# Single staging and input buffers, an interleaved tile head and more work on GpSimd in an eight-core transformer layer

## The chip, the cores and the metric

The kernel runs on the 8 cores of one Trainium2 chip. Each core does one batch row of the input by itself and sends nothing to the others. The metric is the device time of the slowest core, in microseconds. TensorE is called PE, VectorE DVE, ScalarE ACT, GpSimd POOL and SyncE SP in the rows of the profile.

## What is computed

The layer takes x of 4096 rows by 1024 features per core. Cut to what matters (every `_layernorm`, `_ln` and `_rmsnorm` is over the 1024 features):

```python
h = _layernorm(x) * (1 + ca) + sa
x = x + ga * attn(h)          # retention block and gated MLP
h = _layernorm(x) * (1 + cb) + sb
x = x + gb * ffn(h)           # 16x16 head attention per token, and 8 dense experts
# attn: xn = _ln(h); q, k, v = xn@wq, xn@wk, xn@wv       (16 heads of 64)
#       ret = (q k^T * hd**-0.5 * Dmat) v                 Dmat[n,m] = gamma_h**(n-m), n >= m
#       gn = (ret - mean) / sqrt(var + eps) * gn_w + gn_b (mean, var over the 64 of a head)
#       y = h + (silu(xn@wg) * gn) @ wo
#       return y + (silu(u) * g) @ w_out,  u, g = split(_ln(y) @ w_in)
# ffn:  n1 = _rmsnorm(h); q = n1@Wq; k, v = split(n1@Wdown@Wup)
#       att[t,h,g] = softmax_g(q[t,h].k[t,g] / 8);  o[t,h] = sum_g att[t,h,g] v[t,g]
#       y = h + o@Wo;  n2 = _rmsnorm(y)
#       return y + sum_e softmax(n2@Wg)_e * (n2 @ We[e])
```

## The kernel before

The kernel has five stages, each a block of its own; every engine reaches the end of one before any starts the next. Between p1 to p4 the activations go through HBM. Each engine works through its own instructions in program order. A helper keeps for each named tile or PSUM bank its last writer and its readers, and puts the waits before an instruction; every operation also waits for the one before it on its own engine, and every DMA for the one before it on the same semaphore.

**Setup** (L406 to L636) loads constants and weights, works out the modulation vectors and the correction rows, and turns two weight sets to bf16 by way of SBUF: eight strips of w_out (704 KB each as bf16) and eight experts (2 MB each). GpSimd's queue loads a piece with a cast into a staging tile, SP's queue writes it to HBM (`woutbf_s`, `webf_s`). There are two staging tiles, `stage` and `stageB`, taken in turn; a load waits for the spill before last. The first spills stand on SP behind two stores of correction rows.

**p1** (L670 to L1218) is the retention block, in 16 tiles of 256 tokens. For a tile there are: `head1` (loads x, transposes it on PE into banks 2 and 3, ACT copies it to `x_fm`, ACT squares it, DVE casts it to `x_bf`, PE makes the statistics); `headB_gen` (the normalization's coefficients, some 29 operations on [128,1] for each half of the tile, most on DVE, four on ACT, then the normalized tile on DVE); `headB2` (24 DVE operations that make h from `x_fm` and banks 3 and 5); `tail1` (the projections q, k, v and the gate, evacuated by ACT from two banks in turn, and the transposes of k); `tailD` (eight retention steps `retp`, for two halves of the tile and four groups of four heads); `gn1` (the group norm, for each half); and `tailE` (transposes, the output projection, DVE adds h, SP stores `xb1`).

A `retp` is a chain: PE k q, DVE multiplies by the decay matrix (`spt`, L1014), DVE multiplies q by decay powers (`qt_bf`, L1020), PE times v (L1026), ACT copies it (`intr`, L1034), PE times the running state (L1038), DVE adds both (`rettm`, L1048), PE makes the state's update (L1056), DVE updates the state `G` (L1064) and copies it as bf16 to `Gb` (L1070).

The loop at L1192 goes, for tile t: head1(t+1), tailD(t-1), then tail1(t) into which a generator is fed, four steps behind each evacuation. The generator is the group norm of t-1 (both halves), and behind it headB of t+1. Then tailE(t-1) and headB2(t+1). The group norm's second half overwrites the same tile name as the first: its Square on ACT (L1082) waits for the first half's last operation (L1128).

**p2** (L1247 to L1462) is the gated MLP; the change doesn't touch it.

**p3** (L1499 to L1826) is the per-token attention, 16 tiles of 256 tokens, everything wide on DVE and GpSimd. `att_b` does half a tile. First the 16 products q times k_g (L1726), on DVE for even g and on GpSimd for odd, each reduced on DVE (L1731). Then the softmax. Then 16 products of the weights with v_g (L1766, the first of an engine L1758), each added to a running sum (L1773): groups 0 to 8 on DVE into `av3`, 9 to 15 on GpSimd into `av3g`. DVE adds the two sums (L1775). The order is head3(t), proj3(t,0), att_b(t-1,1), proj3(t,1), tail3(t-1), att_b(t,0). `head3` is again a chain of small DVE and ACT operations on `tmT`.

**p4** (L1865 to L2113) is the mixture of experts, 8 tiles of 512 tokens. A tile loads x1 and xf1 (2 MB each, SP), makes the statistics and the gates, multiplies through the eight experts into all eight PSUM banks, and DVE combines; PE transposes the result by way of banks 4 and 5, ACT evacuates, SP stores 4 pieces. The two inputs have two buffers each, by the tile's parity.

Of the kernel before, what the change touches and what calls it, by code (L numbers as in the profile page):

```python
# [102 lines left out]
class Ctx:  # L103
# [101 lines left out]
def build(nc, phases=4):
# [198 lines left out]
    stageB = sb("stageB", [128, NCH * D], BF16, st)  # L404

    def setup(c):  # L406
# [201 lines left out]
        spill_seen = {}  # L608
        for i8 in range(NCH + 8):
            stg = stage if i8 % 2 == 0 else stageB  # L610
            wsp = [spill_seen[i8 - 2]] if i8 - 2 in spill_seen else []
            if i8 < NCH:
                op("gpsimd", lambda e, n=i8, stg=stg: e.dma_start(
                    out=stg[:, 0:NPC * 128].rearrange("p (c n) -> p c n", n=128),
                    in_=woutp_h[:, 128 * n:128 * (n + 1)].rearrange(
                        "(c p) n -> p c n", p=128)),
                    waits=wsp, incs=[(S["dgp"], 16)])
                op("sync", lambda e, n=i8, stg=stg: e.dma_start(
                   out=woutbf_s[n], in_=stg[:, 0:NPC * 128]),
                   waits=[(S["dgp"], S["dgp"].c)], incs=[(sds, 16)])  # L620
            else:
                op("gpsimd", lambda e, x=i8 - NCH, stg=stg: e.dma_start(
                    out=stg[:].rearrange("p (c n) -> p c n", n=D),
                    in_=fWe_h[x].rearrange("(c p) n -> p c n", p=128)),
                    waits=wsp, incs=[(S["dgp"], 16)])
                op("sync", lambda e, x=i8 - NCH, stg=stg: e.dma_start(
                   out=webf_s[x], in_=stg[:]),
                   waits=[(S["dgp"], S["dgp"].c)], incs=[(sds, 16)])
            spill_seen[i8] = (sds, sds.c)
# [40 lines left out]
    def p1(c):  # L670
# [51 lines left out]
        def head1(t):  # L722
            hv, xtv, rows1c, reps1c, hk, xtk, rwk, rpk = pbuf(t)
            for b in range(2):
# [26 lines left out]
            for b in range(2):
# [249 lines left out]
        def retp(b, jp):  # L1001
# [18 lines left out]
            V(lambda e, b=b, j0=j0: e.tensor_tensor(  # L1020
# [49 lines left out]
            V(lambda e, j0=j0: e.tensor_copy(  # L1070
# [4 lines left out]
        def gn1(b):  # L1075
# [32 lines left out]
            V(lambda e, rb_=rb_, gtmp=gtmp: e.tensor_tensor(  # L1108
# [80 lines left out]
        head1(0)  # L1189
# [675 lines left out]
    def p4(c):  # L1865
# [8 lines left out]
            "so4": "BK4", "so5": "BK5"}  # L1874
# [28 lines left out]
        for t in range(min(NTILES or NT4, NT4)):  # L1903
            x14c = x14 if t % 2 == 0 else x14B
            xf14c = xf14 if t % 2 == 0 else xf14B
            xk4 = "x14_%d" % (t % 2)
            xfk4 = "xf14_%d" % (t % 2)
            xf4 = xf14c[:].rearrange("p (f c t) -> p f c t", c=NCH, t=TT)
            x14v = x14c[:].rearrange("p (f c t) -> p f c t", c=NCH, t=TT)
            op("sync", lambda e, t=t, x14c=x14c: e.dma_start(  # L1910
                out=x14c[:].rearrange("p (f n) -> p f n", f=2),
                in_=x1_s[2 * t:2 * t + 2].rearrange("f p n -> p f n")),
                waits=c.dep_waits((), (xk4,)), incs=[(sdh, 16)])
# [206 lines left out]
```

How the kernel before makes its waits and increments, by code:

```python
    def op(self, engine, emit, waits=(), incs=(), reads=(), writes=(), mark=None):  # L138
        if self.section is not None and self.section in SKIP:
            return
        if engine == "tensor":
            waits = list(waits) + [(s, s.c) for s in self.auto_tensor]
        is_dma = any(nn >= 16 for (_, nn) in incs)
        if is_dma:
            waits = list(waits) + [(s, s.c) for (s, _) in incs]
        ss = self.self_sems.get(engine)
        if ss is not None and not is_dma:
            waits = list(waits) + [(ss, ss.c)]
            if not any(s is ss for (s, _) in incs):
                incs = list(incs) + [(ss, 1)]
        waits = list(waits) + self.dep_waits(reads, writes)
        if engine == self.eng_name:
            for (s, v) in waits:
                if v > 0 and self._lastw.get(id(s), -1) < v:
                    self.eng.wait_ge(s.h, v)
                    self._lastw[id(s)] = v
            ins = emit(self.eng)
            for (s, nn) in incs:
                ins = ins.then_inc(s.h, nn)
        for (s, nn) in incs:
            s.c += nn
        if reads or writes:
            if mark is None:
                mark = ss if ss is not None else (incs[-1][0] if incs else None)
            self.register(reads, writes, mark)
```

## Time and profile before

| what | us |
|---|---|
| median of 2 runs | 9881.77 (9823.03 to 9940.5) |
| profiled execution, its own time | 9903.03 |
| its span on the slowest core, 2 | 9901.5 |
| spans of the 8 cores | 9779.7 to 9901.5 |
| DVE busy | 4622.5 (47%) |
| PE busy | 4077.7 (41%) |
| POOL busy | 1970.8 (20%) |
| ACT busy | 1185.6 (12%) |

No engine is busy for half of the span, so the shares say little: what a stage is limited by has to be read from its own waits. Setup lasts to 614.5 us of the span, p1 to about 2720, p2 to about 4510, p3 to about 7937, and p4 from there to the end.

### The profile page before, as it was taken

Reading aid. Unit: us, or ns where it says so; the run is one execution under the profiler, and the core shown is the slowest. Engines: PE = TensorE matmul, PEld = TensorE weight load, DVE = VectorE, ACT = ScalarE, POOL = GpSimd, SP = SyncE. Lnnn points to the kernel's source line nnn. Section 1 sums busy time; section 2 is a strip of 40 time slices with the busy share of each in tenths; the row PEclk is TensorE's granted clock in tenths of the full one; section 3 lists DMA queues with packets and bytes.
Section 4 is the critical chain, followed back from the end, with each engine's and each line's share of the span. In section 5 each row is a group of like instructions: output and inputs, shape, how many; then the busy total and the mean of one; then the engine's idle time right before and its main releaser. Section 6 shows DMA issues by size and latency. Waiting matters only on the chain. (4 is left out here: it accounts for less than half of the span.)

```text
span 9901.5 us, 76409 instructions; the slowest of 8 cores (9779.7 to 9901.5 us)
## 1 busy us (share of the span) xinstructions
PE 4077.7 (41%) x21492; PEld 2112.9 (21%) x21732; DVE 4622.5 (47%) x7456; ACT 1185.6 (12%) x2333; POOL 1970.8 (20%) x854
## 2 busy tenths in 40 slices
PE   4325555555556556661211111111111055566666
PEld 4213333333322222220001000001000022222222
DVE  0025455554412122215887887887887822222222
ACT  0012222222211111110000000000000000000000
POOL 0000000000000000002565554565554600000000
PEclk9756666666678778885555555555555577766666
DMA  5550000000032211122000000000000022222221
GB/s 134 108 121 22 18 26 26 26 26 26 14 69 73 67 50 49 49 65 48 9 9 17 9 9 9 9 9 17 9 9 9 4 109 103 108 94 94 94 85 68
DMA packets 153931, 470.09 MB, mean 47 GB/s; under 512 B 36953, under 2 KB 86233, under 8 KB 130993
## 3 DMA queue, kind: packets, MB, share of 16 engines
q0 software_dynamic: 62752, 237.45, 8.8%
q1 hardware_dynamic: 85970, 218.30, 6.3%
q10 hardware_dynamic: 4800, 9.44, 0.3%
q8 instruction: 189, 3.10, 0.1%
q14 instruction: 220, 1.80, 0.1%
HBM read 408.73 MB, written 107.22 MB: 52 GB/s over the span
## 5 line engine op out<-in xcount | busy, mean ns | idle before, releaser
L2027 PE MATMUL pb<-he_bf,we_sb 128*128 128x512 bf16 x4008 | 992.0, 414 | 50.5 <-DVE he_bf L2012 44.9
L1766 DVE TENSOR_TENSOR prod<-attw,kvtm 128x1024 bf16<-128x1024 bf16 x256 | 747.0, 2918 | 28.5 <-DVE av L1773 2.3
L1773 DVE TENSOR_TENSOR av<-av,prod 128x1024 f32<-128x1024 f32 x256 | 662.0, 2586 | 26.7
L1398 PE MATMUL pb<-xt,winp_sb 128*128 128x512 bf16 x2752 | 619.5, 386 | 111.9 <-DVE xt L1389 106.8
L1773 POOL TENSOR_TENSOR av3g<-av3g,prod3g 128x1024 f32<-128x1024 f32 x192 | 559.1, 2912 | 28.1 <-POOL prod3g L1766 0.9
L1726 POOL TENSOR_TENSOR prod3g<-qtm,kvtm 128x1024 bf16<-128x1024 bf16 x128 | 340.8, 2662 | 1114.0 <-DVE att L1731 1069.6
L2027 PEld LDWEIGHTS pb<-he_bf,we_sb 128*128 128x128 bf16 x4096 | 427.0, 104 | 615.2 <-issue 390.0
L2012 DVE TENSOR_TENSOR he_bf<-min_bf,gb 128x512 bf16<-128x512 bf16 x512 | 217.7, 425 | 701.2 <-PE pb L2027 552.5
L1766 POOL TENSOR_TENSOR prod3g<-attw,kvtm 128x1024 bf16<-128x1024 bf16 x192 | 522.5, 2721 | 27.8 <-POOL av3g L1773 0.4
L1701 PE MATMUL pb<-fWu_sb,z_bf 64*128 64x512 bf16 x128 | 61.4, 480 | 920.8 <-ACT kvtm L1711 679.1
L1280 POOL DMA_DIRECT2D winp_sb<-winp x1 | 0.9, 876 | 2134.3 <-POOLq L1220 2134.3
L1431 PE MATMUL pb<-s_bf,woutb 128*128 128x512 bf16 x1384 | 349.0, 412 | 146.0 <-DVE hm L1435 99.1
L2019 POOL DMA_DIRECT2D we_sb<-webf_s x56 | 29.6, 529 | 1754.6 <-PE pb L2027 1754.6
L1398 PEld LDWEIGHTS pb<-xt,winp_sb 128*128 128x128 bf16 x2816 | 277.9, 99 | 456.8 <-issue 136.6
L1418 POOL DMA_DIRECT2D woutb<-woutbf_s x64 | 33.8, 529 | 1711.2 <-PE pb L1431 1491.0
L1626 PE MATMUL pb<-identf,tmS 128*8 128x128 f32 x32 | 11.9, 372 | 873.1 <-DVE tmS L1624 873.1
L1408 DVE SCALAR_TENSOR_TENSOR s_bf<-pb,v_cuv,su_bf 128x512 bf16<-128x512 f32 x176 | 132.1, 751 | 504.4 <-PE pb L1398 475.8
L1726 POOL TENSOR_TENSOR prod3gb<-qtm,kvtm 128x1024 bf16<-128x1024 bf16 x128 | 343.7, 2685 | 91.0 <-DVE att L1731 86.4
L1441 DVE SCALAR_TENSOR_TENSOR x1c<-hm,v_ga,xfc 128x512 f32<-128x512 f32 x64 | 48.1, 752 | 485.1 <-DMA xfc<-xfm_s 483.2
L1674 PE MATMUL pb<-fWq_sb,hn_bf 128*128 128x512 bf16 x480 | 149.1, 465 | 294.4 <-DVE hn_bf L1663 293.0
L1564 PE MATMUL pb<-v_svB,x_bf 128*128 128x4 bf16 x256 | 11.6, 168 | 563.3 <-ACT x_bf L1561 563.3
L735 PE MATMUL pb<-identf,x_tm 128*128 128x128 f32 x128 | 40.0, 434 | 433.9 <-DMA x_tm<-x 334.1
(436 smaller groups left out, 7571.3 us busy)
## 6 DMA issues: line engine op xcount, KB each, us to landing
we_sb<-webf_s POOLq DMA_DIRECT2D x64, 2048.0 KB, 8.3
woutb<-woutbf_s POOLq DMA_DIRECT2D x64, 704.0 KB, 4.9
xfm_s<-x_fm SPq DMA_DIRECT2D x16, 1024.0 KB, 3.8
xb_s<-xb1t SPq DMA_DIRECT2D x16, 1024.0 KB, 4.8
xb<-xb_s SPq DMA_DIRECT2D x16, 1024.0 KB
xfc<-xfm_s SPq DMA_DIRECT2D x128, 128.0 KB
x_s<-x1c SPq DMA_DIRECT2D x128, 128.0 KB, 2.2
x<-x_s SPq DMA_DIRECT2D x16, 1024.0 KB, 6.8
```

Source lines behind the costliest of these rows:

```text
L735: mmg([(lambda e, j=2 * jp + q, pbx=pbx, q=q, xbuf=xbuf: e.transpose(pbx[:, 128 * q:128 * (q + 1)], xbuf[:, 128 * j:128 * (j + 1)], P["ide ...
L1398: mmg([(lambda e, j=j, ug=ug, kc=kc, bank=bank: e.matmul(bank[:, 0:TT2], winv[:, kc, 256 * j + 128 * ug:256 * j + 128 * (ug + 1)], xt2v[:, ...
L1408: V(lambda e, j=j: e.scalar_tensor_tensor(out=sv3[:, j, :], in0=pb[1][:, 0:TT2], scalar=P["cuv"][:, 2 * j + 1:2 * j + 2], in1=su_bf[:], op ...
L1431: mmg([(lambda e, j=j, wb_=wb_, bank=bank: e.matmul(bank[:, 0:TT2], wb_[:, 128 * j:128 * (j + 1)], sv3[:, j, :], start=(j == 0), stop=(j = ...
L1441: V(lambda e, oc=oc, xfc=xfc, x1c=x1c: e.scalar_tensor_tensor(out=x1c[:], in0=hm2[:], scalar=fm("ga")[:, oc:oc + 1], in1=xfc[:], op0=ALU.m ...
L1674: mmg([(lambda e, b=b, hf=hf, kc=kc, bank=bank: e.matmul(bank[:, 0:512], hnv[:, kc, 128 * b:128 * (b + 1)], wqv[:, kc, 512 * hf:512 * (hf ...
L1701: mmg([(lambda e, b=b, hf=hf, q2=q2, bank=bank: e.matmul(bank[:, 0:512], z_bf[:, 128 * b:128 * (b + 1)], fWu_sb[:, 1024 * hf + 512 * q2:10 ...
L1726: eng0(lambda e, g=g, qb=qb, kvb=kvb, pr0=pr0: e.tensor_tensor(out=pr0[:].rearrange("p (h d) -> p h d", d=HD), in0=qb, in1=kvb[:, 128 * g: ...
L1766: eng(lambda e, g=g, kvb=kvb, pr=pr: e.tensor_tensor(out=pr[:].rearrange("p (h d) -> p h d", d=HD), in0=attw[:].rearrange("p (h g) -> p h ...
L1773: eng(lambda e, pr=pr, acc=acc: e.tensor_add(out=acc[:], in0=acc[:], in1=pr[:]), rd=(pk, ak), wr=(ak,))
L2012: V(lambda e, x=e_, kc=kc, hev=hev: e.tensor_tensor(out=hev[:, kc, :].rearrange("p (f t) -> p f t", t=TT), in0=mvk[:, kc, :, :], in1=gbv[: ...
L2027: hev=hev: e.matmul(pb[oc][:, 0:512], wevv[:, kc, 128 * oc:128 * (oc + 1)], hev[:, kc, :], start=(x == 0 and kc == 0), stop=(x == 7 and kc ...
```

## The change

It does seven things, spread over four stages.

- Setup: one staging tile, `stage`, for all 16 pieces. Each load waits for all spills that stand before it (`w(sds)`, which counts the two stores of correction rows too).
- p1: `head1` becomes a generator of 25 steps. `tailD` takes it, and does five steps after each of its eight retp; what is left comes before tail1. The first tile's head is run through at once, as before.
- p1: in retp the multiply that makes `qt_bf` and the copy to `Gb` go from DVE to GpSimd (`G1`).
- p1: in the group norm the five 1024-wide operations (L1108, L1114, L1120, L1124, L1128) go from DVE to GpSimd.
- p3: DVE takes the groups 0 to 6 of the weighted sum and GpSimd 7 to 15.
- p4: one buffer for each of the two inputs; the loads wait for the readers in the tile before.
- p4: the output transposes go by way of banks 2 and 3, and the bank table knows them there.

The diff, cut to its core (`...` marks what is left out):

```diff
-        spill_seen = {}
-        for i8 in range(NCH + 8):
-            stg = stage if i8 % 2 == 0 else stageB
-            wsp = [spill_seen[i8 - 2]] if i8 - 2 in spill_seen else []
...
+        for n8 in range(NCH):
+            op("gpsimd", lambda e, n=n8: e.dma_start(
+                out=stage[:, 0:NPC * 128].rearrange("p (c n) -> p c n", n=128),
+                in_=woutp_h[:, 128 * n:128 * (n + 1)].rearrange("(c p) n -> p c n", p=128)),
+                waits=[w(sds)], incs=[(S["dgp"], 16)])
+            op("sync", lambda e, n=n8: e.dma_start(out=woutbf_s[n], in_=stage[:, 0:NPC * 128]),
+               waits=[(S["dgp"], S["dgp"].c)], incs=[(sds, 16)])
...
-        def head1(t):
+        def head1_gen(t):
...
-            V(lambda e, b=b, j0=j0: e.tensor_tensor(
+            G1(lambda e, b=b, j0=j0: e.tensor_tensor(
                 out=qt_bf[:].rearrange("p (c t) -> p c t", t=128),
...
-            V(lambda e, j0=j0: e.tensor_copy(
+            G1(lambda e, j0=j0: e.tensor_copy(
                 out=P["Gb"][:, 64 * j0:64 * (j0 + 2)],
...
-            V(lambda e, rb_=rb_, gtmp=gtmp: e.tensor_tensor(
+            G1(lambda e, rb_=rb_, gtmp=gtmp: e.tensor_tensor(
                 out=gtmp[:].rearrange("p (h d) -> p h d", d=HD),
                 in0=rb_.rearrange("p (h d) -> p h d", d=HD),
                 in1=gn16[:, 64:80].unsqueeze(2).broadcast_to([128, 16, HD]),
...
-        def tailD(t):
+        def tailD(t, gA=None):
             for b in range(2):
                 for jp in range(4):
                     retp(b, jp)
+                    if gA is not None:
+                        for _ in range(5):
+                            next(gA, None)
...
-            if t + 1 < NT1:
-                head1(t + 1)
+            gA = head1_gen(t + 1) if t + 1 < NT1 else None
             if t > 0:
-                tailD(t - 1)
+                tailD(t - 1, gA)
+            if gA is not None:
+                for _ in gA:
+                    pass
...
-                eng = V if g < 9 else G_
-                pr = prod3 if g < 9 else prod3g
+                eng = V if g < 7 else G_
+                pr = prod3 if g < 7 else prod3g
...
-            "so4": "BK4", "so5": "BK5"}
+            "so2": "BK2", "so3": "BK3"}
...
-            x14c = x14 if t % 2 == 0 else x14B
-            xf14c = xf14 if t % 2 == 0 else xf14B
...
+            op("sync", lambda e, t=t: e.dma_start(
+                out=x14[:].rearrange("p (f n) -> p f n", f=2),
                 in_=x1_s[2 * t:2 * t + 2].rearrange("f p n -> p f n")),
-                waits=c.dep_waits((), (xk4,)), incs=[(sdh, 16)])
+                waits=c.dep_waits((), ("x14",)), incs=[(sdh, 16)])
...
-                    pbx = pb[4] if jq == 0 else pb[5]
+                    pbx = pb[2] if jq == 0 else pb[3]
```

## Rows read from the trace of the kernel before

**Rows 1.** Windows p1, p3: start:end, us, busy (count) by engine, clock, DMA

```profile
614.50:2720.00 2105.50, 1108.92 (x7952) 692.11 (x7984) 1036.37 (x2869) 519.38 (x1105) 0.00 (x0) 0.68 0.07 25
...
4510.00:7937.00 3427.00, 540.22 (x2896) 269.01 (x2928) 2738.23 (x2691) 285.85 (x529) 1864.38 (x676) 0.55 0.04 12
```

**Rows 2.** Setup: a spill's issue, DMA issues (to landing), SP's waits (total, times, longest)

```profile
381.10 0.32 SPq L618 DMA_DIRECT2D woutbf_s<-stage  x1
...
stageB<-woutp POOLq DMA_DIRECT2D x4, 704.0 KB, 8.0
...
w_wk<-wk POOLq DMA_DIRECT2D x1, 2048.0 KB, 15.5
...
SPq L155 <- DMA webf_s<-stageB: 6.0, 1, 6.0
...
SPq L155 <- DMA woutbf_s<-stage: 3.5, 1, 3.5
```

**Rows 3.** A tile's start in p1: windows as in rows 1, timeline (start, us)

```profile
1626.90:1639.90 13.00, 1.60 (x6) 0.87 (x6) 10.54 (x24) 0.56 (x2) 0.00 (x0) 0.57 0.48 161
1639.90:1648.00 8.10, 5.03 (x48) 2.77 (x46) 1.23 (x1) 4.41 (x8) 0.00 (x0) 0.50 0.32 132
...
1640.78 2.70 PE L735 MATMUL pb<-identf,x_sq 128*128 128x128 f32 x8
```

**Rows 4.** Timeline: a retp step, this tile's group norm, the last tile

```profile
1654.24 0.32 PE L1056 MATMUL pb<-vtm,ktm 128*64 128x64 bf16 x4
...
1655.71 0.66 DVE L1064 SCALAR_TENSOR_TENSOR v_G<-v_G,sb_GBLKc,pb 128x64 f32<-128x64 f32 x2 [0.17 <-DVE rettm L1048]
...
1656.88 0.42 DVE L1014 TENSOR_TENSOR spt<-pb,sb_DTc 128x256 bf16<-128x256 f32 x1 [0.17 <-DVE v_Gb L1070]
...
1658.46 0.29 PE L1038 MATMUL pb<-v_Gb,qt_bf 64*128 64x64 bf16 x4
...
1659.23 0.29 DVE L1048 TENSOR_TENSOR rettm<-intr,pb 128x128 bf16<-128x128 bf16 x1 [0.94 <-ACT intr L1034]
...
1683.80 1.22 DVE L1078 TENSOR_REDUCE gn<-rettm 128x16 f32<-128x1024 bf16 x1
...
2534.74 182.63 SPq L1170 DMA_DIRECT2D xb_s<-xb1t  x3
...
2583.62 1.22 DVE L1078 TENSOR_REDUCE gn<-rettm 128x16 f32<-128x1024 bf16 x1
```

**Rows 5.** Timeline: the group norm and headB in that tile's tail1

```profile
1689.77 1.23 DVE L1108 TENSOR_TENSOR wointm<-rettm,gn 128x1024 bf16<-128x1024 bf16 x1
...
1694.81 1.06 ACT L1082 ACTIVATE wointm<-rettm 128x1024 bf16<-128x1024 bf16 x1 [4.07 <-DVE wointm L1128]
...
1704.32 0.16 DVE L774 TENSOR_SCALAR tmT<-pb 128x1 f32<-128x1 f32 x1
...
1710.33 0.16 DVE L844 SCALAR_TENSOR_TENSOR tmT<-tmT 128x1 f32<-128x1 f32 x1
```

**Rows 6.** Timeline of p3: GpSimd alone, then both engines in the weighted sum

```profile
4587.70 2.12 POOL L1726 TENSOR_TENSOR prod3gb<-qtm,kvtm 128x1024 bf16<-128x1024 bf16 x1
...
5612.81 2.72 POOL L1766 TENSOR_TENSOR prod3g<-attw,kvtm 128x1024 bf16<-128x1024 bf16 x1
5615.67 2.92 POOL L1773 TENSOR_TENSOR av3g<-av3g,prod3g 128x1024 f32<-128x1024 f32 x1
5618.85 2.79 POOL L1726 TENSOR_TENSOR prod3g<-qtm,kvtm 128x1024 bf16<-128x1024 bf16 x1 [0.27 <-POOL av3g L1773]
...
5613.85 2.76 DVE L1773 TENSOR_TENSOR av<-av,prod 128x1024 f32<-128x1024 f32 x1
...
5627.28 1.23 DVE L1775 TENSOR_TENSOR aotm<-av,av3g 128x1024 bf16<-128x1024 f32 x1 [0.17 <-DVE av L1773]
```

**Rows 7.** Timeline of p4, SP's queue, at the end of the first tile

```profile
8165.14 15.63 SPq L2057 DMA_DIRECT2D out<-outtm  x4
8180.88 0.38 SPq L1910 DMA_DIRECT2D x14B<-x_s  x1
```

More of the change, by code:

```diff
@@ L606, in setup @@
         V(lambda e: e.memset(P["Gb"][:], 0.0))
-        spill_seen = {}
-        for i8 in range(NCH + 8):
-            stg = stage if i8 % 2 == 0 else stageB
-            wsp = [spill_seen[i8 - 2]] if i8 - 2 in spill_seen else []
[L612 to L629, printed above, removed]
+        for n8 in range(NCH):
[5 more added lines that the diff above has]
+               waits=[(S["dgp"], S["dgp"].c)], incs=[(sds, 16)])
+        for ee in range(8):
+            op("gpsimd", lambda e, x=ee: e.dma_start(
+                out=stage[:].rearrange("p (c n) -> p c n", n=D), in_=fWe_h[x].rearrange("(c p) n -> p c n", p=128)),
+                waits=[w(sds)], incs=[(S["dgp"], 16)])
+            op("sync", lambda e, x=ee: e.dma_start(out=webf_s[x], in_=stage[:]),
+               waits=[(S["dgp"], S["dgp"].c)], incs=[(sds, 16)])
         op("sync", lambda e: e.nop(), waits=[w(sds), w(sdh), (S["dhw"], S["dhw"].c)])
@@ L762, in head1 @@
                     rd=("xsq",), wr=("st2_%d" % b,))
+                yield
         def headB_gen(t):
@@ L1188, in p1 @@
         NT1 = NTILES or NT
-        head1(0)
+        for _ in head1_gen(0):
+            pass
         for _ in headB_gen(0):
@@ L1888, in p4 @@
         NT4 = T // TT4
+        xf4 = xf14[:].rearrange("p (f c t) -> p f c t", c=NCH, t=TT)
         xq4 = xfsq[:].rearrange("p (c t) -> p c t", t=TT)
+        x14v = x14[:].rearrange("p (f c t) -> p f c t", c=NCH, t=TT)
         mvk = min_bf[:].rearrange("p (f c t) -> p c f t", c=NCH, t=TT)
@@ L1903, in p4 @@
         for t in range(min(NTILES or NT4, NT4)):
-            x14c = x14 if t % 2 == 0 else x14B
-            xf14c = xf14 if t % 2 == 0 else xf14B
[L1906 to L1911, printed above, removed]
+            op("sync", lambda e, t=t: e.dma_start(
+                out=x14[:].rearrange("p (f n) -> p f n", f=2),
                 in_=x1_s[2 * t:2 * t + 2].rearrange("f p n -> p f n")),
-                waits=c.dep_waits((), (xk4,)), incs=[(sdh, 16)])
-            c.register((), (xk4,), sdh)
-            op("sync", lambda e, t=t, xf14c=xf14c: e.dma_start(
-                out=xf14c[:].rearrange("p (f n) -> p f n", f=2),
+                waits=c.dep_waits((), ("x14",)), incs=[(sdh, 16)])
+            c.register((), ("x14",), sdh)
+            op("sync", lambda e, t=t: e.dma_start(
+                out=xf14[:].rearrange("p (f n) -> p f n", f=2),
                 in_=xf1_s[2 * t:2 * t + 2].rearrange("f p n -> p f n")),
-                waits=c.dep_waits((), (xfk4,)), incs=[(sdh, 16)])
-            c.register((), (xfk4,), sdh)
+                waits=c.dep_waits((), ("xf14",)), incs=[(sdh, 16)])
+            c.register((), ("xf14",), sdh)
             for f in range(2):
-                A_(lambda e, f=f, xf14c=xf14c: e.activation(
-                    out=xfsq[:], in_=xf14c[:, f * NCH * TT:(f + 1) * NCH * TT],
-                    func=AF.Square), rd=(xfk4,), wr=("xfsq",))
+                A_(lambda e, f=f: e.activation(
+                    out=xfsq[:], in_=xf14[:, f * NCH * TT:(f + 1) * NCH * TT],
+                    func=AF.Square), rd=("xf14",), wr=("xfsq",))
                 for b in range(2):
```

39 lines of the change are left out of this document (22 added, 17 removed).

## The prediction

> **What bounds the kernel now.** I read the windows by stage first. The reader is to see that no engine bounds the whole: the setup waits for transfers, the attention stage (p1, L648 to L1218) keeps each engine about half busy or less, and in p3 VectorE is busy 2738 of 3427 us with GpSimd beside it [rows 1]. So the change is worth what it does to chains inside a stage, and it touches four stages. In each I looked, in the timeline, for the wait that ends last. In the setup it is transfers, load after load, up to the first load of p1 [rows 2]. In p1 a tile takes some 130 us (2105 for 16, [rows 1]) and is a string of chains, each bound by waits between engines [rows 3 to 5]. In p3 VectorE's and GpSimd's products take turns [rows 6]. In p4 the next tile's loads are issued behind the output stores [rows 7].
>
> **Setup, one staging buffer.** Now load i+1 runs beside spill i. Afterwards every load waits for all spills before it, the first one too: it waits for the two correction stores on SP, which end just before the first spill at 381.1. From there all sixteen pairs are serial. A 704 KB load lands in 8.0 us and its spill in 3.5; a 2 MB load (the one of wk had the queues nearly to itself) in 15.5, its spill alone in 6.0 [rows 2]. Eight pairs of 11.5 and eight of 21.5 are 264 us; now 381.1 to 614.5 is 233 us [rows 1, 2]. That is +31, and with a few tenths for each of 32 hand-overs I take **+36**. Bounds: +10, if loads alone are faster than these rows, which partly overlapped, and +45.
>
> **p1, head1 spread over tailD.** Today head1(t+1) stands ahead of the eight retp steps in every queue. Its transposes cannot start until headB2 has read x_fm (VectorE, to 1639.9), and then VectorE does one instruction in 8.1 us [rows 3]. The last iteration, which has no head1, shows what that is worth: from the xb1 store to the first gn reduce it takes 2583.6 - 2534.7 = 48.9 us, where the tile of rows 3 takes 1683.8 - 1626.9 = 56.9 [rows 3, 4]. So at most 8.0 us a tile go. The order of SP's transfers does not change: x is loaded behind the same xb1 store. What comes back: the x_bf cast, 1.23 us [rows 3], now stands in VectorE's retp chain; and the five steps put behind a retp delay the next retp's first matmuls. VectorE needs those, without the Gb copy, 1.8 us after this retp's last PE work (1656.4 after 1654.6, [rows 4]), and two pairs of transposes are about 1.3 us of PE (eight take 2.70, [rows 3]); the two groups with more cost some tenths each. I take 8.0 - 1.3 - 1.2 = 5.5 us, in 14 tiles (the first has no tailD, the last no head1): **-77**. Bounds 0 and -112.
>
> **p1, two small operations to GpSimd.** In a retp, VectorE's G ends at 1656.37 and the next spt starts at 1656.88, 0.17 after the Gb copy between them [rows 4]. Without the copy spt can start 0.17 after G: 0.34 less, 128 times, **-43**. The qt multiply brings nothing: it lies in the gap in which VectorE waits for ACT (rettm at 1659.23). But GpSimd now runs Gb(k), then qt(k+1), and the matmul on qt, now at 1658.46 and then at 1658.1, waits for both: 1.7 us after G, with some 0.3 more before it decides [rows 4]. No row has so small an operation on GpSimd. By proportion to the 1024-wide row of 2.12 us [rows 6] they take 0.27 and 0.53, and 0.8 with hand-overs of 0.3 fits. If each had the whole 2.12 as a fixed cost, 4.5 us would meet 2.0: +2.5 a retp. I take proportion, since they are 4 and 8 times narrower.
>
> **p1, the group norm's five wide operations to GpSimd.** On VectorE they run from 1689.77 until ACT is released at 1694.81, 5.0 us [rows 5]. On GpSimd an un-held 1024-wide product took 2.12 us, with 0.14 between two [rows 6]: 5 x 2.12 + 4 x 0.14 = 11.2, so +6.2 for each half tile. (Bounds by rows: 1.98 without the wait, 2.92 with one, so +5.5 to +10.) In the first half ACT's Square of the second half waits for the last of them (now 4.07 us at 1694.81), and behind that Square in ACT's queue stand the evacuations that free PE's two banks. In the second half VectorE no longer does the five and goes on to headB's [128,1] arithmetic after 0.9 us more than today (1705.2 for 1704.32). There it meets GpSimd, at work from 1705.3 to 1716.5. In p3 a VectorE operation with two SBUF inputs does not run beside a GpSimd one: L1773 takes 2.76 us beside one, where the sum L1775, as wide, takes 1.23 alone, and it ends 1.98 before the GpSimd operation beside it does [rows 6]. If that goes for [128,1] as well, about one such operation gets through per GpSimd operation, and L844 ends with GpSimd's last, plus 0.6 to 2.4 us for what is left: 1717.1 to 1718.9 instead of 1710.5. ACT's L848, right behind it, holds the k evacuations and with them PE. So +6.6 to +8.4, I take 7.4, in 15 tiles: **+111**. Where the hold spares small operations it is 0.9 x 15 = +14. The last tile's two halves lie open: **+13**.
>
> GpSimd being slow at this is what the Trainium skill says as well, "GPSIMD Engine Reference", section on engine selection: elementwise work on a tile belongs on VectorE, GpSimd being some 2 times slower with two inputs. Its section on performance gives 4497 ns for 2048 fp32 elements; half of that, 2.25 as an estimate, for the 2.12 here would make the total about 15 us more. No run here shows that width.
>
> **p3, seven groups on VectorE and nine on GpSimd.** In lockstep a pair costs both engines the same 5.9 us. VectorE would be done with group 6 at 5616.61, GpSimd with its seventh at 5618.59 [rows 6]. Two more groups un-held are 4 x 2.12 + 4 x 0.14 = 9.0: the last sum starts at 5627.8, today 5627.28. Today GpSimd fills that time with the next products (5618.85), which hold VectorE's last groups; so the rebalancing only trades. +0.5 x 31: **+15** (at 1.98 it is 0; the last one, with no such products today, +3). The next products then run after the sum, 4.5 us. Ahead of tail3 VectorE idles there; ahead of head3 it starts on tmT arithmetic at once, and if that is held its operations with two SBUF inputs wait for the end of the second product, or of each of the two in turn: 1.6 to 3.0 us in 15 places, **+35**, or 0.
>
> **p4, single buffers and other banks.** x14B is loaded at 8180.88, right after the four output stores, since SP runs in order [rows 7]; the second buffer never prefetched. Its readers are done before the stores are issued. The output transposes on banks 2 and 3 end before the next tile's statistics, which wait for that load. **0**.
>
> **Sum.** 36 - 77 - 43 + 111 + 13 + 15 + 3 + 35 = +93. The profiled execution took 9903.0 (span 9901.5), so 9996; it stands 21 above the median of the runs, 9881.8, and against that it is **9975 us**, +0.9%. Its own range, with hold and small-op prices a little off: 9920 to 10040.
>
> **Rivals.**
> - *Small operations are not held.* GpSimd and VectorE overlap in headB and head3: +14 for +111 and 0 for +35, a sum of -39, so 9843. For it: no row has a [128,1] operation beside a GpSimd one. Against: each product of p3 was held whole. A rule bears on it, in the Trainium skill, "GPSIMD Engine Reference", section "Key points": the SBUF interfaces are shared, with contention for VectorE instructions with two SBUF inputs, and no width is named. By that rule the forecast's case holds; rows 6 agree for 1024 elements, nothing shows it for one.
> - *Interleaving gives back what it saves*: each retp is stretched by the transposes and casts put into it. For it: PE has only some tenths to spare between two retps. Then -77 is 0 and the time is 10052.
> - *Slower by over 2%: GpSimd's fixed cost in retp.* Place: the matmul on qt. Gb and qt free of charge up to 2.0 us together; each us beyond that costs 128. The forecast crosses +198 at 0.8 us beyond, that is at 1.3 us each, hand-overs aside; at 2.12 each it is +2.5 x 128 = +320, so 10295. For it: no small row. Against: proportion.
> - *Faster by over 2%* would need more than every gain at its bound (-112 - 43 with no cost but the setup's is -119); I keep a little for what no row shows, such as PE's clock, which was granted at 0.50 (its lower level, 1.2 GHz) while head1 ran [rows 3].
>
> **How the numbers follow.** Chances: forecast 0.50, not held 0.20, gives back 0.13, fixed cost 0.10 (a small part of it under 2%), others 0.07. The range 9830 to 10090 takes in the first three and their scatter of some 30 us, and leaves out about 0.18. Two per cent (198 us) is about what a measurement can tell here, the two runs of before being 1.2% apart. Faster 0.04, within 0.84, slower 0.12.
>
> **What would show it.** Setup: p1's first x load near 650. Tile period in p1 about as before with retp at about 4.1 us and the wait before ACT's second Square near 10 us; headB operations with two SBUF inputs of 0.16 us now up to 2 us long. If those stay 0.16, the second case is right. In p3 the sum's start unchanged within 0.5 us, head3 some 2 us longer. In p4 nothing moves. Wrong at the root would be a retp of over 5 us, or x14 loads that come later than the stores.

## The result and the profile after

The change makes the kernel slower by about one per cent: the ratio of its time to that of the kernel before is **1.0105, 95% interval 1.0065 to 1.0145**. Over all runs the median is 10028.2 us against 9965.6 and the lowest 9907.5 against 9823.0, a difference of 84.5. The forecast was +93 us, +0.9%. Some executions of either kernel have PE at a lower granted clock on some cores; the ratio is of the runs without that, and as the profiled execution of after had it in p1, p2 and p4, stages are compared by the shortest of the eight cores (setup, which differs from core to core, by their median).

A stage is counted from SP's first load of it to SP's first load of the next (x in p1, `brow` in p2, `corr_fbq` in p3, `xf` in p4):

| stage | before | after | difference | forecast |
|---|---|---|---|---|
| setup | 612.7 | 661.8 | +49 | +36 |
| p1 | 2104.9 | 2125.9 | +21 | +4 |
| p3 | 3434.2 | 3453.7 | +20 | +53 |
| p4 | 1860.7 | 1860.8 | 0 | 0 |
| sum | | | +90 | +93 |

The sum is nearly the forecast's, and no line of it but the last is. That is what the experiments below take apart.

Setup of after, core 2, SP's queue in the timeline (start, us from the first issue to the last; answers [rows 2]).

```profile
386.26 82.97 SPq L612 DMA_DIRECT2D woutbf_s<-stage  x8
489.90 160.94 SPq L618 DMA_DIRECT2D webf_s<-stage  x8
657.26 0.33 SPq L717 DMA_DIRECT2D x_tm<-x  x1
```

The DMA issues of that stretch (KB each, median us from issue to landing):

```profile
stage<-fWe POOLq DMA_DIRECT2D x8, 2048.0 KB, 15.9
webf_s<-stage SPq DMA_DIRECT2D x8, 2048.0 KB, 6.3
stage<-woutp POOLq DMA_DIRECT2D x8, 704.0 KB, 7.9
woutbf_s<-stage SPq DMA_DIRECT2D x8, 704.0 KB, 3.0
```

The first spill comes 5.2 us later than before, and a 2 MB pair takes about 160.94 / 7 = 23.0 us, of which load and spill are 22.2. A 704 KB pair takes 82.97 / 7 = 11.85 us, of which they are 10.9.

p1 of after, core 2, timeline: the start of a tile (answers [rows 3, 4]).

```profile
1542.11 0.33 SPq L1171 DMA_DIRECT2D xb_s<-xb1t  x1
...
1559.34 0.42 DVE L1012 TENSOR_TENSOR spt<-pb,sb_DTc 128x256 bf16<-128x256 f32 x1 [0.17 <-DVE v_G L1062]
1559.36 0.29 POOL L1068 CAST v_Gb<-v_G 128x128 bf16<-128x128 f32 x1 [65.46 <-DVE v_G L1062]
1559.80 0.67 POOL L1018 TENSOR_TENSOR qt_bf<-qfm,sb_GROWc 128x256 bf16<-128x256 bf16 x1
...
1590.46 1.22 DVE L1076 TENSOR_REDUCE gn<-rettm 128x16 f32<-128x1024 bf16 x1
```

From the xb1 store to the first group-norm reduce it is 48.35 us, where it was 56.9 [rows 3, 4]. The two small operations take GpSimd 0.29 and 0.67 us, and the next spt starts 0.17 after G, as the forecast had it.

The same tile, group norm and headB (answers [rows 5]): the wide operations on GpSimd, ACT's second Square, and DVE's [128,1] operations.

```profile
1607.60 1.06 ACT L1080 ACTIVATE wointm<-rettm 128x1024 bf16<-128x1024 bf16 x1 [10.23 <-POOL wointm L1126]
...
1612.29 1.90 POOL L1106 TENSOR_TENSOR wointm<-rettm,gn 128x1024 bf16<-128x1024 bf16 x1 [4.79 <-DVE gn L1103]
1612.72 1.49 DVE L780 TENSOR_TENSOR tmT<-tmT 128x1 f32<-128x1 f32 x1
1614.32 0.16 DVE L783 TENSOR_TENSOR tmT<-tmT 128x1 f32<-128x1 f32 x1
...
1618.65 2.12 POOL L1122 TENSOR_TENSOR wointm<-wointm,gnbrep 128x1024 bf16<-128x1024 bf16 x1
1618.95 0.15 DVE L803 TENSOR_SCALAR tmT<-tmT 128x1 f32<-128x1 f32 x1
...
1620.91 2.12 POOL L1126 TENSOR_TENSOR wointm<-wointm,gtm 128x1024 bf16<-128x1024 bf16 x1
1621.16 1.89 DVE L821 TENSOR_TENSOR tmT<-tmT 128x1 f32<-128x1 f32 x1
...
1624.88 0.16 DVE L842 SCALAR_TENSOR_TENSOR tmT<-tmT 128x1 f32<-128x1 f32 x1
```

The same product of headB on core 2 of before, with GpSimd idle:

```profile
1704.85 0.16 DVE L782 TENSOR_TENSOR tmT<-tmT 128x1 f32<-128x1 f32 x1
```

ACT's second Square waits 10.23 us for the first half's last operation; before it was 4.07. Behind it, a product of two columns, 0.16 us of work, is there for 1.49 or 1.89 us and ends when GpSimd's operation ends (1621.16 + 1.89 is 1623.05; 1620.91 + 2.12 is 1623.03). The next one slips through in the gap between two GpSimd operations (L783, 0.16). An operation with one column is not held: L803 takes 0.15 us in the middle of GpSimd's L1122. From the first reduce to L842, headB's last operation ahead of its second Ln (L844 in before and in most kernels below), it is 34.4 us, where it was 26.5 [rows 4, 5].

p3 of after, core 2, timeline: the sum, and head3 behind it beside the next products (answers [rows 6]).

```profile
5580.71 1.22 DVE L1779 TENSOR_TENSOR aotm<-av,av3g 128x1024 bf16<-128x1024 f32 x1 [10.74 <-POOL av3g L1777]
5580.87 3.04 POOL L1730 TENSOR_TENSOR prod3g<-qtm,kvtm 128x1024 bf16<-128x1024 bf16 x1 [0.27 <-POOL av3g L1777]
5583.06 0.86 DVE L1587 TENSOR_TENSOR tmT<-tmT 128x1 f32<-128x1 f32 x1
5584.05 2.12 POOL L1730 TENSOR_TENSOR prod3gb<-qtm,kvtm 128x1024 bf16<-128x1024 bf16 x1
5585.47 0.72 DVE L1601 TENSOR_TENSOR tmT<-tmT 128x1 f32<-128x1 f32 x1
```

VectorE idles 10.74 us for the sum, and two `tensor_tensor` of head3 are held: the first ends at 5583.92 and GpSimd's first product at 5583.91, the second at 5586.19 and the second product at 5586.17.

In p4 of after SP's queue issues the load of x1 0.15 us behind the output stores (8294.91 after 8280.68 + 14.08), as it did with two buffers, 0.11 behind them [rows 7].

### The profile page after: what moved, and what is told of

It is laid out like the page before. It is cut to its first block and busy times, and to the rows that moved or that the text cites. A ratio compares the mean times of both kernels' runs of the same rounds, so it can differ in the third digit from the quotient of the medians.

```text
span 10063.3 us, 76812 instructions; the slowest of 8 cores (9938.8 to 10063.3 us)
## 1 busy us (share of the span) xinstructions
PE 4136.2 (41%) x21492; PEld 2130.1 (21%) x21732; DVE 4205.0 (42%) x6912; ACT 1186.6 (12%) x2333; POOL 2674.6 (27%) x1398
## 5 line engine op out<-in xcount | busy, mean ns | idle before, releaser
L2025 PE MATMUL pb<-he_bf,we_sb 128*128 128x512 bf16 x4008 | 1049.5, 431 | 51.4 <-DVE he_bf L2010 44.7
L1777 POOL TENSOR_TENSOR av3g<-av3g,prod3g 128x1024 f32<-128x1024 f32 x256 | 694.9, 2715 | 37.3 <-POOL prod3g L1770 0.9
L1770 POOL TENSOR_TENSOR prod3g<-attw,kvtm 128x1024 bf16<-128x1024 bf16 x256 | 646.2, 2524 | 37.3 <-POOL av3g L1762 0.4
L1770 DVE TENSOR_TENSOR prod<-attw,kvtm 128x1024 bf16<-128x1024 bf16 x192 | 560.2, 2918 | 20.1
L1777 DVE TENSOR_TENSOR av<-av,prod 128x1024 f32<-128x1024 f32 x192 | 530.3, 2762 | 21.1 <-DVE prod L1770 1.4
L1068 POOL CAST v_Gb<-v_G 128x128 bf16<-128x128 f32 x128 | 51.9, 406 | 1368.7 <-DVE v_G L1062 1285.3
L1730 POOL TENSOR_TENSOR prod3gb<-qtm,kvtm 128x1024 bf16<-128x1024 bf16 x128 | 319.6, 2497 | 92.9 <-DVE att L1735 88.3
L1024 PE MATMUL pb<-vtm,spt 128*128 128x64 bf16 x512 | 47.5, 232 | 476.9 <-DVE spt L1012 476.9
## 6 DMA issues: line engine op xcount, KB each, us to landing
stage<-fWe POOLq DMA_DIRECT2D x8, 2048.0 KB, 15.9
```

What stands on the lines that cost most here:

```text
L1730: eng0(lambda e, g=g, qb=qb, kvb=kvb, pr0=pr0: e.tensor_tensor(out=pr0[:].rearrange("p (h d) -> p h d", d=HD), in0=qb, in1=kvb[:, 128 * g: ...
L1770: eng(lambda e, g=g, kvb=kvb, pr=pr: e.tensor_tensor(out=pr[:].rearrange("p (h d) -> p h d", d=HD), in0=attw[:].rearrange("p (h g) -> p h ...
L1777: eng(lambda e, pr=pr, acc=acc: e.tensor_add(out=acc[:], in0=acc[:], in1=pr[:]), rd=(pk, ak), wr=(ak,))
L2025: hev=hev: e.matmul(pb[oc][:, 0:512], wevv[:, kc, 128 * oc:128 * (oc + 1)], hev[:, kc, :], start=(x == 0 and kc == 0), stop=(x == 7 and kc ...
```

## The experiments

Each kernel is the kernel before with the edit shown, unless it says otherwise. Stage lengths are counted as above.

### Each part of the change alone

**One staging buffer.**

```diff
-            stg = stage if i8 % 2 == 0 else stageB
-            wsp = [spill_seen[i8 - 2]] if i8 - 2 in spill_seen else []
+            # one tile, and every load:  waits=[w(sds)]
```

> The kernel before with the setup's single staging buffer alone. The sum has +36 us for it (10 to 45), all of it ahead of p1's first x load, and nothing after it: ratio 1.0036 (1.001 to 1.0045). In the profile of the whole change that load came some 42 us later. Rival: the serial loads are each faster without a spill beside them and the setup gives little, +10 or less.

Setup 663.6 us, +51; p1, p3 and p4 as before (2105.2, 3431.8, 1860.2). The ratio, 1.0046 (0.9955 to 1.0138), is too wide for an effect of half a per cent, so the stage decides. The part is real, and the sum had it too small: by 15 us here, by about 10 when all kept traces are compared (two staging tiles 608.6 to 622.3 us in eleven, 616 on average; one tile 658.9 to 663.6 in three, 661).

**Interleaving.**

```diff
-            if t + 1 < NT1:
-                head1(t + 1)
+            gA = head1_gen(t + 1) if t + 1 < NT1 else None
             if t > 0:
-                tailD(t - 1)
+                tailD(t - 1, gA)      # five steps of gA behind each retp
```

> The kernel before with head1 of the next tile spread over the retp steps alone. By the sum -5.5 us in each of 14 tiles, -77 us, ratio 0.992; p1's tile period 124.1 where it is 129.6. Rival (interleaving gives back what it saves): the retp steps with transposes and casts in them are as much longer as head1 is shorter, period 129 to 130, ratio 1.000.

Ratio 0.9801 (0.9690 to 0.9911); p1 2009.3, -96 us. Timeline of this kernel, core 4: a tile's xb1 store, the cast that now stands in the chain, the first group-norm reduce.

```profile
1588.82 0.33 SPq L1181 DMA_DIRECT2D xb_s<-xb1t  x1
...
1619.99 1.23 DVE L750 CAST x_bf<-x_fm 128x2048 bf16<-128x2048 f32 x1 [0.17 <-DVE v_Gb L1078]
...
1639.41 1.22 DVE L1086 TENSOR_REDUCE gn<-rettm 128x16 f32<-128x1024 bf16 x1
```

50.6 us for 56.9 [rows 3, 4]: 6.3 of the possible 8.0 stay. Of the 1.7 that come back, 1.4 are the cast (1.23 + 0.17); the transposes between the steps delay little. "Gives back what it saves" is refuted.

**The two small operations on GpSimd.**

```diff
-            V(lambda e, b=b, j0=j0: e.tensor_tensor(       # qt_bf
+            G1(lambda e, b=b, j0=j0: e.tensor_tensor(
...
-            V(lambda e, j0=j0: e.tensor_copy(              # Gb
+            G1(lambda e, j0=j0: e.tensor_copy(
```

> The kernel before with the two small operations of a retp (the bf16 copy of G, the multiply that makes qt) on GpSimd alone. By the sum 0.34 us less in each of 128 steps, -43 us, ratio 0.9957; a retp of 4.44 becomes 4.1. Rival (a fixed cost on GpSimd): the matmul on qt waits for GpSimd, a retp of 4.44 or more, ratio 1.000 and above.

Ratio 0.9924 (0.9852 to 0.9996); p1 2070.0, -35 us. Timeline of this kernel, core 4: one retp to the next.

```profile
1375.79 0.42 DVE L1014 TENSOR_TENSOR spt<-pb,sb_DTc 128x256 bf16<-128x256 f32 x1 [0.17 <-DVE v_G L1064]
...
1376.25 0.67 POOL L1020 TENSOR_TENSOR qt_bf<-qfm,sb_GROWc 128x256 bf16<-128x256 bf16 x1
...
1377.37 0.29 PE L1038 MATMUL pb<-v_Gb,qt_bf 64*128 64x64 bf16 x4
...
1379.97 0.42 DVE L1014 TENSOR_TENSOR spt<-pb,sb_DTc 128x256 bf16<-128x256 f32 x1 [0.17 <-DVE v_G L1064]
```

A step takes 4.18 us; before, on the same core, it took 4.44 (spt at 1645.78 and 1650.22), so 0.26 less. GpSimd is done at 1376.92, 0.45 before PE wants both results, so the fixed cost is refuted: 0.29 and 0.67 us are near the proportion's 0.27 and 0.53.

**The group norm on GpSimd.**

```diff
-            V(lambda e, rb_=rb_, gtmp=gtmp: e.tensor_tensor(
+            G1(lambda e, rb_=rb_, gtmp=gtmp: e.tensor_tensor(
...                                    # and the four that follow it
```

> The kernel before with the group norm's five wide operations on GpSimd alone. By the sum +7.4 us in each of 15 tiles and +13 in the last, +124 us, ratio 1.0125, with [128,1] products of two SBUF tensors of 0.16 us up to 2 us long beside GpSimd. Rival (small operations are not held): +0.9 a tile, +27 us, ratio 1.0027.

Ratio 1.0132 (1.0061 to 1.0202); p1 2245.2, +140 us: the forecast's case and not its rival, 16 us above the forecast. Two kernels further down take the mechanism apart.

**Seven groups on VectorE in p3.**

```diff
-                eng = V if g < 9 else G_
+                eng = V if g < 7 else G_        # pr, acc, pk, ak and g in (0, 7) likewise
```

> The kernel before with seven of sixteen groups on VectorE in p3, and nine on GpSimd, alone. By the sum +0.5 us in 31 half tiles and +3 in the last, and +2.3 us in each of 15 head3, +53 us, ratio 1.0053. The profile of the whole change has p3 21 us longer (3436 to 3457): by that, 1.0021, all of it in head3. Rival: the loop itself is longer and head3 is not.

p3 3457.4, +23 us; ratio 1.0052 (0.9962 to 1.0141). Timeline of this kernel, core 4: the loop's first product, GpSimd's last product, the sum, and the first small operation held behind it.

```profile
5480.43 1.23 DVE L1758 TENSOR_TENSOR av<-attw,kvtm 128x1024 f32<-128x1024 bf16 x1
...
5523.47 1.93 POOL L1766 TENSOR_TENSOR prod3g<-attw,kvtm 128x1024 bf16<-128x1024 bf16 x1
...
5527.76 1.23 DVE L1775 TENSOR_TENSOR aotm<-av,av3g 128x1024 bf16<-128x1024 f32 x1 [10.74 <-POOL av3g L1773]
...
5529.76 1.22 DVE L1583 TENSOR_TENSOR tmT<-tmT 128x1 f32<-128x1 f32 x1
```

From the loop's start to the sum it is 47.33 us; before, on the same core and at the same place, 47.25. So the loop is unchanged, and the 23 us are head3's two held products.

### Is it the hold?

**Only the second half of the group norm on GpSimd.** The first half stays on VectorE, so ACT's second Square waits no longer than before, and what is left is GpSimd beside headB.

```diff
-            V(lambda e, ...                # the five wide operations
+            WIDE = G1 if b == 1 else V
+            WIDE(lambda e, ...
```

> The kernel before with the group norm's five wide operations on GpSimd for the second half of a tile alone; the first half stays on VectorE, so the second Square waits no longer than before. If GpSimd holds headB's small products, VectorE's 5 us of relief are spent on them: by the profile of the whole change 12.4 us from the last group-norm value to headB's last product where it was 11.3, so +1.1 us and what follows from it in 15 tiles, p1 2106 + 16 to 40 = 2122 to 2146, ratio 1.002 to 1.004. Rival (not held): VectorE is simply rid of five operations, p1 2106 - 74 = 2032, ratio 0.9925.

Ratio 1.0125 (1.0014 to 1.0235); p1 2149.6, +45. VectorE has 5 us less to do in each tile, and a tile takes 2.5 us more. Timeline of this kernel, core 4: from the last group-norm value to the end of L844.

```profile
1587.58 0.18 DVE L1105 TENSOR_TENSOR gn<-gn 128x16 f32<-128x16 f32 x1 [0.72 <-ACT gn L1102]
1587.96 1.90 POOL L1109 TENSOR_TENSOR wointm<-rettm,gn 128x1024 bf16<-128x1024 bf16 x1 [120.55 <-DVE gn L1105]
...
1600.28 0.16 DVE L844 SCALAR_TENSOR_TENSOR tmT<-tmT 128x1 f32<-128x1 f32 x1
```

12.9 us here and 12.5 on average over the tiles, for 11.3 before, though VectorE's own five operations are gone from the stretch. Without a hold p1 was expected at 2032. The stretch is 1.2 of the 2.5 us a tile; the rest was not traced. (In after the same stretch is 12.6 us on average.)

**The held form written in another way.** The kernel after the change, with headB's two-column `tensor_tensor` as `tensor_scalar`:

```diff
-                V(lambda e: e.tensor_mul(out=tm[:, 9:10], in0=tm[:, 1:2], in1=tm[:, 1:2]),
+                V(lambda e: e.tensor_scalar_mul(out=tm[:, 9:10], in0=tm[:, 1:2], scalar1=tm[:, 1:2]),
...                                          # seven more for each half of the tile
```

> The changed kernel, with headB's [128,1] products, sums and differences of two SBUF columns (tensor_tensor) written as tensor_scalar with the second column as the per-partition scalar; the two scalar_tensor_tensor with two SBUF columns stay. If it is the two-tensor form that GpSimd holds, they take 0.16 to 0.21 us again beside the group norm's wide operations: from the first half's last group-norm value to the Ln that follows, 12.4 us becomes about 6.5, and p1 goes from 2127 to some 2040 us, the whole to a ratio near 1.000. Rival (the operations are not held, the delay is the GpSimd chain itself or a common cause): p1 stays at 2127, ratio 1.009. The two scalar_tensor_tensor, which then meet GpSimd at work, show whether that form is held as well.

p1 2090.8, -35 us against after. The whole time shows no gain (lowest of six runs 10003.3 us, 9907.5 for after), so only the stage speaks for it. Timeline, core 4:

```profile
1738.99 2.12 POOL L1120 TENSOR_TENSOR wointm<-wointm,gnwrep 128x1024 bf16<-128x1024 bf16 x1
...
1739.87 0.21 DVE L820 TENSOR_SCALAR tmT<-tmT 128x1 f32<-128x1 f32 x1
...
1741.25 2.12 POOL L1124 TENSOR_TENSOR wointm<-wointm,gnbrep 128x1024 bf16<-128x1024 bf16 x1
...
1742.07 1.32 DVE L844 SCALAR_TENSOR_TENSOR tmT<-tmT 128x1 f32<-128x1 f32 x1
```

The rewritten ones take 0.21 us beside GpSimd. The two-column `scalar_tensor_tensor` that was left is held, 1.32 us, to the end of GpSimd's operation (1743.39 and 1743.37). So the form with two tensors in SBUF is held even at one column, and the one-column `tensor_scalar` is not. But 35 us is less than the 87 expected: the `scalar_tensor_tensor` is held at the end of the chain, one `tensor_tensor` behind it (L854) for 1.57, and ACT's Ln stands behind an evacuation that waits for PE.

**Statistics of both halves first, then all ten wide operations.** Interleaving and the two small operations as in the change, headB as in the last kernel, and the group norm with columns and names of its own for each half:

```diff
-            for _ in gn1(0):
-                yield
-            for _ in gn1(1):
-                yield
+            for f_ in (gnst, gnwide):      # statistics (VectorE, ACT); wide (GpSimd)
+                for b in range(2):
+                    for _ in f_(b):
+                        yield
```

> The kernel before with three things: head1 spread over the retp steps and their two small operations on GpSimd, both as in the change; the group norm's statistics of both halves on VectorE and ACT first, in columns of their own, and then the ten wide operations on GpSimd; and headB's small products as tensor_scalar. If what cost time in the change's group norm is the wait of the second Square for GpSimd and the held small operations, both are gone here, and VectorE is rid of ten operations that took 5 us a half tile: p1 2106 - 94 - 34 - 15 x 10 = some 1830 to 1850 us, ratio 0.973. Rival (GpSimd's 21 us of wide operations are themselves on the path, or hold other work): p1 at 2000 or above, ratio 0.99 or more.

p1 1988.5: the same as the two gaining parts alone (1988.7, below), not 1830 to 1850. The Square no longer waits, yet nothing is gained. Timeline, core 4:

```profile
1512.54 1.90 POOL L1132 TENSOR_TENSOR wointm<-wointm,gn 128x1024 bf16<-128x1024 bf16 x1
1513.12 1.35 DVE L1101 TENSOR_SCALAR gn<-gn 128x16 f32<-128x16 f32 x1
...
1524.22 0.21 DVE L803 SCALAR_TENSOR_TENSOR tmT<-tmT,v_nscal,pb 128x1 f32<-128x1 f32 x1 [4.02 <-ACT tmT L800]
```

The second half's statistics now meet GpSimd: a one-input `tensor_scalar` of 16 columns is held 1.35 us, which none of one column was, and the `scalar_tensor_tensor` behind it (L1107) takes 1.90 for 0.18. Then the Ln comes too late for its place among ACT's evacuations, and VectorE waits 4.02 us for it. My theory was right on the hold and wrong on what taking away two holds would bring: they moved to other operations.

### What the change is worth without its losing parts

**The two gaining parts together** (interleaving, two small operations; the diffs above).

> The kernel before with the two parts of the change that gain: head1 spread over the retp steps, and the two small operations of a retp on GpSimd; everything else as before. If the parts add, p1 is 2106 - 94 - 34 = 1978 us and the ratio 0.987. If they stand in each other's way (in the whole change p1 is 2127 where the three parts of it alone sum to 2118), up to 9 us more, ratio 0.988.

Ratio 0.9859 (0.9745 to 0.9973); p1 1988.7, -116 us, where the two alone sum to -131. So 14 us come back when both are there. Two places are seen in this kernel's timeline, core 4:

```profile
1481.73 0.42 DVE L1022 TENSOR_TENSOR spt<-pb,sb_DTc 128x256 bf16<-128x256 f32 x1 [0.45 <-PE pb L1013]
...
1506.64 1.22 DVE L1093 TENSOR_REDUCE gn<-wointm 128x16 f32<-128x1024 bf16 x1 [0.66 <-ACT wointm L1090]
```

With Gb off its chain, VectorE is sometimes ready before PE has done the transposes put in between (0.45 us instead of 0.17), and ACT's Square, behind an evacuation that waits for PE, doesn't start earlier with the reduce (0.66; 0.40 where interleaving was alone). The remainder was not traced.

**All of p3's weighted sum on VectorE.**

```diff
-                eng = V if g < 9 else G_
+                acc = av3 if g == 0 else prod3     # all on V; the last add writes aotm
```

> The kernel before with all sixteen groups of p3's weighted sum on VectorE, and the last addition straight into the output. If the two engines hold each other there, GpSimd's help is worth less than it costs: 31 un-held operations of 1.23 us at about 0.13 apart are 42.2 us, where loop and sum take 48.5 now, so -6.3 us in 32 half tiles, -200 us, ratio 0.980; if the two products fetched ahead for the next half hold the loop by 1.5 us each, -105, ratio 0.989. Rival (GpSimd's share is a true gain): the loop takes 17 operations' time and 14 more, over 48.5 us, ratio 1.00 or above.

p3 3268.5, -166 us; the lowest run of the whole 9668.5 us against 9826.5. Timeline of this kernel, core 0: the loop's first and last operation.

```profile
5422.05 1.23 DVE L1753 TENSOR_TENSOR av<-attw,kvtm 128x1024 f32<-128x1024 bf16 x1
...
5461.93 1.23 DVE L1763 TENSOR_TENSOR aotm<-av,prod 128x1024 bf16<-128x1024 f32 x1
```

31 operations on VectorE alone take 41.1 us from start to end. 17 on VectorE and 13 on GpSimd took 48.5, the last addition included. GpSimd's share was a loss of 7.4 us in each of 32 loops, 237 in all, and 166 are gained. Some comes back: GpSimd's products for the next half now run beside the softmax and hold its subtraction. Its group over p3, in the costliest groups (busy us, mean ns of one | idle before):

```profile
L1737 DVE TENSOR_TENSOR att<-att,s 128x256 f32<-128x256 f32 x32 | 60.0, 1874 | 3.3
```

1.87 us for the 0.43 before: 46 us in all. The other 25 were not traced.

**Gaining parts and all of p3's sum on VectorE** (the last two together).

> The two gaining parts of the change, and all sixteen groups of p3's weighted sum on VectorE. If the gains of separate stages add: p1 1978 and p3 3272 us where they were 2106 and 3436, -292 us, ratio 0.970. Rival: the shorter stages lose some of it to PE's clock or to p4, ratio 0.975 or above.

Ratio 0.9728 (0.9583 to 0.9873); p1 1988.6, p3 3269.8: gains of different stages add.

**And the second half of the group norm on GpSimd, with no held form in headB.** As the last kernel, with `WIDE = G1 if b == 1 else V`, and in headB the two-column `scalar_tensor_tensor` as `tensor_scalar` too:

```diff
-                V(lambda e: e.scalar_tensor_tensor(out=tm[:, 8:9], in0=tm[:, 9:10],
-                  scalar=2.0, in1=tm[:, 8:9], op0=ALU.mult, op1=ALU.add),
+                V(lambda e: e.tensor_scalar(out=tm[:, 8:9], in0=tm[:, 9:10],
+                  scalar1=2.0, scalar2=tm[:, 8:9], op0=ALU.mult, op1=ALU.add),
```

> As the kernel with the two gaining parts and all of p3's weighted sum on VectorE, and the group norm's five wide operations of the second half on GpSimd, with every small operation of headB that has two SBUF columns written as tensor_scalar, the scalar_tensor_tensor too. If only the two-tensor forms are held, nothing in headB is held now and VectorE's relief of 4.9 us a tile stands: p1 1978 - 74 = 1904 us at best; with ACT's Ln waiting behind evacuations of a slower PE, as the run with the two forms left in showed, about half, 1940. Ratio 0.963 to 0.967. Rival: the rest of the chain takes it all back, p1 1978, ratio 0.970.

Ratio **0.9655 (0.9537 to 0.9772)**; p1 1945.7, 43 us less than without. Timeline, core 4:

```profile
1496.57 0.18 DVE L1115 TENSOR_TENSOR gn<-gn 128x16 f32<-128x16 f32 x1 [0.72 <-ACT gn L1112]
...
1505.27 0.21 DVE L854 TENSOR_SCALAR tmT<-tmT 128x1 f32<-128x1 f32 x1
```

The stretch of 12.9 us is 8.9. The same GpSimd operations in the same place were a loss of 45 us beside the held form and are a gain of 43 beside the other. They are counted from different kernels, though: the 45 from the kernel before, the 43 from the kernel just above, whose retp and p3 are other ones. The rewriting without the move was not run; by itself it has no gain to give, as one operation takes 0.21 us instead of 0.16. This is the best version found, faster than both kernels.

## Why the prediction was right, step by step

**What bounds the kernel.** The reading by stages held: every difference is found inside the stage where an edit stands, and p4 did not move.

**Setup, +36 (10 to 45): +49 to +51, outside the bounds.** The transfers were priced rightly: eight times 15.9 + 6.3 and eight times 7.9 + 3.0 us are 265 for the forecast's 264. The term that was too small is the hand-overs: "a few tenths for each of 32 hand-overs" went into the sum with 5 us, 0.16 each. Measured, a 2 MB pair has 0.8 us beside its transfers and a 704 KB pair 0.95: 0.4 to 0.5 each, some 14 in all. On core 2, whose rows the forecast used, the stage ends at 657.3 where "near 650" stood, 42.6 us later than before and inside the bounds; by the averages over the kept traces it is +46.

**Interleaving, -77 (0 to -112): -96.** The mechanism is right. The transposes do take PE about as long as was said (1.1 us for the two pairs), but what the sum took off for the delay they make was too dear: of 8.0 us it took 2.5 for cast and delay together, and measured were 1.4 for the cast and about 0.3 for the delay.

**Two small operations, -43: -35.** A step gains 0.26 and not 0.34, as G now starts 0.24 behind the second rettm and not 0.17. Proportion was the right choice for GpSimd's price.

**The group norm, +111 and +13: +140.** The two terms of a tile came out near the forecast. The wait of the Square (6.2 a tile) measured 5.9 (11.2 us from the last group-norm value to the Square, for 5.3). HeadB's delay (1.2) measured 1.3 on average (12.6 us from the second half's last group-norm value to the end of L844, for 11.3). Together, from the first half's last value to L844, it is 6.9 us a tile for the 7.4 of the sum. The hold is as described: "about one such operation gets through per GpSimd operation, and L844 ends with GpSimd's last, plus 0.6 to 2.4 us". In after, core 2, it ended 2.0 behind it, in the kernel with this edit alone, core 4, 1.2. But a tile takes 138.4 us for 129.6, 8.8 more. The sum left out the other 1.9, about 28 us in 15 tiles: what the longer idle of PE does to the rest of the tile. PE's windows of the first half's group norm and of headB, on core 4 of before and of the kernel with this edit alone (start:end, us, busy of PE, PEld, DVE, ACT, POOL with counts, granted clock, DMA):

```profile
1673.96:1680.68 6.72, 2.13 (x18) 1.69 (x18) 5.92 (x8) 2.02 (x4) 0.00 (x0) 1.00 0.01 1
1695.00:1707.50 12.50, 12.45 (x70) 6.83 (x70) 4.58 (x28) 4.75 (x13) 0.00 (x0) 1.00 0.00 0
```

```profile
1612.33:1624.68 12.35, 2.12 (x18) 1.69 (x18) 1.40 (x2) 1.82 (x3) 10.14 (x5) 0.73 0.00 0
1640.00:1654.00 14.00, 13.01 (x55) 6.11 (x56) 4.56 (x27) 4.57 (x13) 0.00 (x0) 0.81 0.01 2
```

PE has the same 18 matmuls to do in a stretch that is 5.6 us longer, and is granted 0.73 in it; at the projections of v behind headB it is at 0.81 where it had 1.00. ACT's evacuations, and headB's second Ln among them, wait for PE. The second pair of windows is 1.5 us longer. That is where most of the 1.9 us a tile went; it is read from rows, and no run changed the clock alone.

**p3, +15, +3 and +35: +20 in all.** The loop cost 0.08 us a time and not 0.5. An un-held product with a broadcast takes GpSimd 1.93 us; the forecast took 2.12 from another row, and its own lower bound, 1.98, would have given 0. In head3 the hold was there, two operations of 0.7 to 1.2 us, 1.43 us of delay for the 2.33 taken (39.55 us from the sum to the next reduce on core 4, for 38.12).

**p4, 0: 0.**

**The rivals.** "Not held" falls with the rows of after and with the second half alone (+45, where p1 would have been 73 us shorter). "Gives back" falls with interleaving alone. The fixed cost falls with 0.29 and 0.67 us. The likeliest case was the right one, but its number owes something to luck: setup and p1 were together 30 us too low, p3 33 too high. The whole time of 9975 us can't be compared: it was counted from a median of two runs, 9881.8, and over all runs before's median is 9965.6. Only the difference can.

On the rule that was weighed: the Trainium skill, "GPSIMD Engine Reference", "Key points", names contention with VectorE instructions that have two SBUF inputs, and the traces now agree with it down to a width of one, 0.16 us become up to 1.9. The Trainium skill's page "SBUF — State Buffer", "Who interferes with whom", goes further: an instruction with at most one SBUF input doesn't contend outside the two-port modes, while copies, casts and `tensor_scalar` can enter these. The runs agree with both halves of that: 0.21 us for one column of `tensor_scalar`, 1.35 for sixteen.

## What to carry over

Before work is moved to a slower engine, ask which operations will run beside it, and look in the trace for one that was beside such work already: here GpSimd's help cost more than it gave in p3's sum, where VectorE had two-input operations of full width at the same time, and in the second half of the group norm, where it had some of one column. Rewriting the held operations (a column as a per-partition scalar) can turn the same move from a loss into a gain. And when a forecast's total comes out, check its terms one by one: here errors of up to 33 us, shown by edits tried alone, cancelled.

## What had not been expected of the hardware

- The hold goes by form and reaches down to one column: two columns of [128,1] in `tensor_tensor` or `scalar_tensor_tensor` 0.16 us alone and up to 1.9 beside GpSimd; the same arithmetic as `tensor_scalar` 0.21 beside it, where a `tensor_scalar` of 16 columns was held 1.35; a `scalar_tensor_tensor` whose second tensor is in PSUM 0.22 beside it.
- It goes the other way too. GpSimd's 128x128 copy takes 0.29 us, and 1.35 when VectorE's cast of 2048 elements has begun just before it (1572.24 and 1572.26 in after); its product behind the sum takes 3.04 instead of 2.12.
- Two engines sharing p3's sum were slower than one: 48.5 us against 41.1 for the same 30 products and sums and the last addition.
- GpSimd's price for 1024 elements depends on the operands: 1.90 to 1.93 us with a broadcast, 2.11 to 2.12 without, where VectorE takes 1.23 [rows 5] and 0.69 (L1120 of before) for the same two kinds of bf16 operation.
